# One kernel on all engines: where the norms' scales are made, softmax by pairs of token tiles, and new orders of work

**Profiler page.** How to read it: one execution, slowest core, us unless ns; L and a number is a source line. 1 busy time by engine, 2 the same in 40 slices (tenths; PEclk the granted TensorE clock), 3 DMA queues, 4 the chain that set the end, 5 groups by cost and what they waited for, 6 DMA issues and landing times. The chain is left out here.

```text
span 269.1 us, 4496 instructions; the slowest of 8 cores (267.5 to 269.3 us)
## 1 busy us (share of the span) xinstructions
PE 236.2 (88%) x1582; PEld 186.5 (69%) x1582; DVE 228.4 (85%) x367; ACT 175.8 (65%) x420; POOL 204.1 (76%) x108
## 2 busy tenths in 40 slices
PE   8899999787788988878988899979988978999994
PEld 3354677567566765767788698677857868889783
DVE  5567598889999999997989999767886899989972
ACT  2389999988898887991377457453456154466670
POOL 1010999879886889789969999934028979999994
PEclk9999999979999998899999999999999999999999
DMA  6935215552576363630000000000000000000002
GB/s 130 264 57 156 41 39 79 101 76 71 73 132 87 88 84 82 88 71 0 1 2 0 2 0 0 4 0 0 4 0 0 2 0 2 0 0 2 2 0 78
DMA packets 7651, 12.24 MB, mean 45 GB/s; under 512 B 749, under 2 KB 2925, under 8 KB 7502
## 3 DMA queue, kind: packets, MB, share of 16 engines
q1 hardware_dynamic: 7630, 11.97, 23.9%
HBM read 11.38 MB, written 0.59 MB: 44 GB/s over the span
## 5 line engine op out<-in xcount | busy, mean ns | idle before, releaser
L729 POOL TENSOR_TENSOR weighed<-hs,c_sb 128x1024 f32<-128x1024 f32 x32 | 76.7, 2407 | 22.2 <-DVE hs L928 17.4
L928 DVE TENSOR_TENSOR_SCAN hs<-d_a,bank 128x1024 f32<-128x1024 f32 x32 | 72.6, 2282 | 5.3 <-ACT d_a L1259 2.8
L1452 PE MATMUL bank<-late,q_arena 128*128 128x128 f32 (+2 forms) x356 | 48.6, 285 | 2.7 <-ACT q_arena L1392 1.1
L1452 PEld LDWEIGHTS bank<-late,q_arena 128*128 128x128 f32 x356 | 44.7, 192 | 8.6 <-issue 2.2
L1259 ACT ACTIVATE d_a<-q_arena,middle 128x511 f32<-128x511 f32 x64 | 41.9, 714 | 4.7 <-DVE hs L928 4.4
L1456 PEld LDWEIGHTS bank<-early,weighed 128*128 128x128 f32 x256 | 30.0, 147 | 12.4 <-POOL weighed L729 8.1
L1456 PE MATMUL bank<-early,weighed 128*128 128x128 f32 x256 | 35.2, 286 | 3.7 <-POOL weighed L729 3.7
L1456 PE MATMUL bank<-early,q_arena 128*128 128x128 f32 x296 | 35.2, 273 | 1.8 <-POOL q_arena L629 1.0
L1452 PE MATMUL bank<-q_arena,early 128*128 128x512 f32 (+2 forms) x76 | 34.0, 553 | 1.8 <-DVE hs L928 1.8
L1456 PEld LDWEIGHTS bank<-early,q_arena 128*128 128x128 f32 x296 | 32.8, 141 | 2.7 <-issue 2.3
L629 POOL TENSOR_TENSOR q_arena<-q_arena 128x2048 f32<-128x2048 f32 x8 | 32.7, 4101 | 0.7 <-ACT q_arena L1365 0.7
(11 more groups left out here) (192 smaller groups left out, 409.3 us busy)
## 6 DMA issues: line engine op xcount, KB each, us to landing
c_sb<-c_rows SPq DMA_DIRECT2D x32, 256.0 KB, 4.8
late<-in_late SPq DMA_DIRECT2D x1, 1029.0 KB
q_xin<-in_x SPq DMA_DIRECT2D x2, 256.0 KB, 6.4
out<-q_xa SPq DMA_DIRECT2D x4, 128.0 KB, 2.0
rows<-in_rows SPq DMA_DIRECT2D x1, 336.0 KB, 9.7
early<-in_early SPq DMA_DIRECT2D x1, 325.0 KB, 5.8
middle<-in_middle SPq DMA_DIRECT2D x1, 273.0 KB, 7.0
up<-in_up SPq DMA_DIRECT2D x1, 186.9 KB
```

The lines of the kernel that those rows point to most:

```text
L729: pool.tensor_tensor(weighed[:, k % 2, :, :], hs[:, k % 2, :, :], c_sb[:, k % C_SLOTS, None, :].broadcast_to([P, HALVES, TOK]), ALU.mult) \
L928: dve.tensor_tensor_scan(hs[:, k % 2, :, :].rearrange("p h t -> p (h t)"), d_a[:, k % 2, :, :].rearrange("p h t -> p (h t)"), input_of(g). ...
L1452: return pe.matmul(out, lhsT, rhs, start=start, stop=stop)
```

**Old kernel.**

| what | value |
| --- | --- |
| time, median of 3 runs | 271.33 us (271.31 to 271.55) |
| the profiled execution's own time | 271.21 us |
| its span (slowest core; all cores 267.5 to 269.3) | 269.3 us |
| TensorE (PE) busy | 236.2 us, 88% |
| VectorE (DVE) busy | 228.4 us, 85% |
| GpSimd (POOL) busy | 204.1 us, 76% |
| ScalarE (ACT) busy | 175.8 us, 65% |
| granted TensorE clock, slowest core | 0.987 of full speed |

**Computes.**

```python
x = x + mamba(layernorm(x))        # d_inner 256, 16 states, scan over 512 tokens
x = x + ffn(layernorm(x))          # ffn = the block below, its own x + ... inside
x = x + linear_attention(layernorm(x))
x = x + ffn(layernorm(x))

def _layernorm(x, eps=1e-05):
    return (x - mean(x)) / sqrt(var(x) + eps)

def _L0_ffn_ref(x, ...):
    h = _rmsnorm(x, gamma1)                               # eps 1e-06
    q, k, v = ...                                         # 16 heads of 8
    att = softmax(einsum('bthd,btgd->bthg', q, k) / sqrt(8))   # 16 x 16 for each token
    out = einsum('bthg,btgd->bthd', att, v)
    x = x + (out @ Wo + bo)
    h2 = _rmsnorm(x, gamma2)
    gate = softmax(h2 @ Wg + bg)                          # 8 experts
    return x + einsum('btd,edf,bte->btf', h2, We, gate)

# linear_attention ends in (y - mu) / sqrt(var + 1e-06) * gamma + beta
```

**Modification.**

1. **Scales of the norms.** Before, VectorE added the eps to the variance in an instruction of its own (`variance`, `norm2`), and either GpSimd raised it to -0.5 or ScalarE took exp(-0.5 ln). Now all scales are made by ScalarE straight from the moments, and the eps is the bias of the logarithm. GpSimd makes only the shifts (minus mean times scale) that ScalarE's normalizing needs.
2. **Softmax by pairs.** The subtraction of the maxima (`shift`), and the exponential (`prob`), take two token tiles in one instruction. The two score banks are now neighbours (`extra`, `extra + 1`), and v's bank is `high`. A product with v, or the next pair's scores, wait for a whole pair.
3. **New orders** of all four lists. Steps that change engine, by count: products of the probabilities with v (`pv`) 11 to 9 on GpSimd and 5 to 7 on VectorE; `m1.u:0` from GpSimd to VectorE; `m0.bu:4` from GpSimd to ScalarE; gated expert outputs, three net from VectorE to ScalarE; expert sums (`share`) 17 to 19 on GpSimd and two fewer on TensorE; `l0.nrm` from VectorE to ScalarE and `c1.scaled` the other way.

```diff
-                ring = (self.extra + 1, self.high)
+                ring = (self.extra, self.extra + 1)
...
-                self.v_bank = (self.extra, self.extra)
+                self.v_bank = (self.high, self.high)
...
-            def rsqrt(s, norm, at):
-                pool.wait_ge(s.var_ready.sem, NORM_OF[norm])
-                return pool.tensor_tensor(s.rstd[:, at:at + TILES], s.var[:, at:at + TILES], minus_half[:, 0:TILES],
-                                          ALU.pow)
...
+            def shifts(s, layer, columns_used=(0,)):
+                pool.wait_ge(s.var_ready.sem, NORM_OF[layer])
+                link(pool, s.pool_steps, pool.tensor_scalar(s.minus_mean[:, :], s.mv[:, :, 0], -1.0, None, ALU.mult))
+                pool.wait_ge(*scaled(s.number, layer))
+                for at in columns_used:
+                    ins = pool.tensor_tensor(s.shift[:, at:at + TILES], s.minus_mean[:, :], s.rstd[:, at:at + TILES], ALU.mult)
+                return ins
...
-            def variance(s, at, eps):
-                return dve.tensor_reduce(s.var[:, at:at + TILES], s.mv[:, :, 1:2 + eps:eps], AX.X, ALU.add)
...
                 if step == "shift":
...
+                    two = slice(2 * c, 2 * c + 2)
...
-                    score = score_of(b, s, p, c).rearrange("p (h g) -> p h g", g=H)
-                    link(dve, s.steps, dve.tensor_reduce(s.peak[:, c, :], score, AX.X, ALU.max))
-                    dve.tensor_tensor(s.prob[:, c, :].rearrange("p (h g) -> p h g", g=H), score,
-                                      s.peak[:, c, :, None].broadcast_to([P, H, H]), ALU.subtract) \
+                    score = bank[:, ring[0]:ring[1] + 1, 0:PAIRS].rearrange("p c (h g) -> p c h g", g=H)
+                    link(dve, s.steps, dve.tensor_reduce(s.peak[:, two, :], score, AX.X, ALU.max))
+                    dve.tensor_tensor(s.prob[:, two, :].rearrange("p c (h g) -> p c h g", g=H), score,
+                                      s.peak[:, two, :, None].broadcast_to([P, 2, H, H]), ALU.subtract) \
                         .then_inc(s["shifted"].sem, 1)
...
-            def rsqrt(s, norm, scale, var):
-
-                functions("natural_log_exp_and_others")
-                act.wait_ge(s.var_ready.sem, norm)
-                link(act, s.scalar_steps, act.activation(scale, var, ACT.Ln))
-                act.activation(scale, scale, ACT.Exp, scale=-0.5).then_inc(s.rstd_by_scalar.sem, 1)
+            def rsqrt(s, scale, n_eps, variance):
+
+                for n, at in enumerate(n_eps):
+                    ins = act.activation(scale[:, n * variance.shape[1]:(n + 1) * variance.shape[1]], variance, ACT.Ln, bias=eps[:, at:at + 1])
+                link(act, s.scalar_steps, ins)
+                act.activation(scale, scale, ACT.Exp, scale=-0.5).then_inc(s.rstd_ready.sem, 1)
...
-                    act.activation(s.prob[:, c, :], s.prob[:, c, :], ACT.Exp, scale=SCALE) \
+                    act.activation(s.prob[:, 2 * c:2 * c + 2, :], s.prob[:, 2 * c:2 * c + 2, :], ACT.Exp, scale=SCALE) \
```

More of the change, by code:

```diff
@@ L49 @@
+a0.share:0 a0.share:1 a0.share:2 a0.share:3 a0.share:4 a0.share:5 l0.shift a1.xx1 a1.share:0 l0.xb a1.share:2
+a1.share:4 a1.share:5 l1.xb c0.shift c0.qk:0 c0.qk:2 c0.qk:3 c0.pv:0 c1.shift c0.pv:3 c1.qk:1 c1.qk:3 c0.xx1 c1.pv:1
+c1.pv:2 c1.pv:3 c0.share:0 t1.xx1:0 c0.share:4 c0.share:5 c0.share:6 t1.xx1:1 t1.share:0 c0.share:7 t1.share:4
+t1.share:5 t1.share:6
 """
 VECTOR_PLAN = """
-m0.norm m0.nrm m0.taps m0.taps1 m1.norm m1.nrm m0.weights m0.rows m0.u:0 m0.u:1 m0.bx:0 m0.scan:0 m0.bx:1 m0.scan:1
@@ L52 @@
[L52 to L61, removed]
@@ L62 @@
-c1.shift:1 c1.score:3 c0.norm2 c1.shift:2 c0.logits c1.shift:3 c0.gate c0.gated:0 c1.total c1.rec c1.sum:0 c1.pv:3
-t1.o:0 c1.sum:2 c1.sum:3 t1.norm2:0 c0.gated:6 t1.o:1 t1.logits:0 t1.gate:0 t1.norm2:1 t1.gated:0 t1.gated:1
-t1.logits:1 t1.gate:1 t1.gated:4 t1.gated:6 c0.y:0 c0.y:1 t1.gated:7 t1.y:0 t1.y:1
+m0.norm m0.nrm m0.taps m0.taps1 m1.norm m1.nrm m0.rows m0.weights m0.u:0 m0.u:1 m0.bx:0 m0.scan:0 m0.bx:1 m0.scan:1
+m0.bx:2 m0.scan:2 m0.scan:3 m0.scan:4 m0.bx:5 m0.scan:5 m0.rows_low m0.scan:6 m0.scan:7 m0.bx:8 m0.scan:8 m0.scan:9
@@ new lines @@
+m0.scan:10 m0.bx:11 m0.scan:11 m1.u:0 m0.scan:12 m0.scan:13 m0.bx:14 m0.scan:14 m0.scan:15 m1.scan:0 m1.bx:1 m1.scan:1
+m0.gate m1.scan:2 m1.scan:3 m1.bx:4 m1.scan:4 m1.scan:5 a0.norm m1.scan:6 m1.bx:7 m1.scan:7 m1.scan:8 m1.scan:9
+m1.bx:10 m1.scan:10 m0.fold m1.scan:11 m1.scan:12 m1.bx:13 m1.scan:13 m0.fold_low m1.scan:14 m1.scan:15 a0.qk:0
+a0.qk:1 m1.gate a0.score:0 a0.shift:0 a0.qk:3 a1.norm a0.pv:1 a0.shift:1 a0.total a0.rec a0.pv:2 a0.sum:2 a1.qk:1 a0.o
+a1.score:0 a1.score:1 a1.shift:0 a0.logits a0.gate a1.score:3 a1.shift:1 a1.pv:1 a1.pv:3 a1.total a1.rec a1.sum:2
@@ new lines @@
+a1.sum:3 a1.o a0.y:0 a0.y:1 l0.norm a1.logits a1.gate a1.gated:0 a1.gated:1 l0.k l0.q l0.k_sum l0.v l0.kv a1.gated:4
+l0.out l0.xl c0.norm a1.gated:7 c0.scaled a1.y:0 a1.y:1 l1.norm l1.nrm c0.qk:1 l1.k l1.q l1.k_sum c0.score:1 l1.v
+c0.shift:0 l1.kv c0.pv:1 l1.out l1.xl c1.norm c0.shift:1 c1.scaled c0.total c0.pv:2 c0.rec c0.sum:2 c1.qk:0 c0.o
+c1.qk:2 c1.score:1 c1.shift:0 c1.score:3 c0.logits c1.shift:1 c0.gate c1.total c1.pv:0 c1.rec c1.sum:0 c1.sum:2 t1.o:0
+c0.gated:4 c1.sum:3 c0.gated:6 t1.o:1 t1.logits:0 t1.gate:0 t1.gated:0 t1.gated:1 t1.logits:1 t1.gated:2 t1.gate:1
@@ L65 @@
+t1.gated:4 t1.gated:5 c0.y:0 c0.y:1 t1.y:0 t1.y:1
 """
 SCALAR_PLAN = """
[L67 to L70, removed]
@@ L81 @@
-c1.prob:2 c1.prob:3 c0.gated:1 c0.gated:2 c0.gated:3 c1.rw c1.rt c0.gated:4 t1.x1:0 t1.squares:0 t1.x1T:0 c0.gated:5
-t1.rstd:0 c0.gated:7 t1.gate:0 t1.x1:1 t1.squares:1 t1.x1T:1 t1.rstd:1 t1.gated:2 t1.gate:1 t1.gated:3 t1.gated:5
+m0.rstd m0.nT m0.tap m0.conv:0 m0.conv:1 m0.z:0 m0.z:1 m1.rstd m0.dt_low m0.rows_hi m0.rates m0.soft:0 m0.soft:1 m1.nT
+m0.decay:0 m0.bt m1.tap m0.ut:0 m0.decay:1 m0.decay:2 m0.ut:1 m0.bu:3 m0.bu:4 m0.decay:3 m0.decay:4 m0.bu:6 m0.decay:5
+m1.conv:0 m1.conv:1 m0.rows_mid m0.gains m1.z:0 m1.z:1 m0.decay:6 m0.decay:7 m0.bu:9 m0.decay:8 m0.decay:9 m0.bu:10
@@ new lines @@
+a1.rstd a0.st:3 a1.scaled a0.prob:1 a1.hT a0.rw a1.q a1.k a0.rt a1.nrm a0.x1 a0.squares a0.rstd2 a0.x1T a1.v a1.prob:0
+a0.gate a1.st:2 a0.gated:0 a0.gated:1 a0.gated:2 a1.prob:1 a0.gated:3 a0.gated:4 a0.gated:5 a0.gated:6 a0.gated:7
+a1.rw a1.rt a1.x1 a1.squares a1.x1T l0.rstd a1.rstd2 l0.nrm l0.nT a1.gate l0.k_exp l0.q_exp l0.k_sq l0.k_rstd
+a1.gated:2 a1.gated:3 l0.kvo l0.out_rstd a1.gated:5 a1.gated:6 c0.rstd c0.hT l1.rstd c0.k c0.q l1.nT c0.nrm l1.k_exp
+l1.q_exp l1.k_sq l1.k_rstd c0.st:0 c0.v c0.prob:0 l1.kvo l1.out_rstd c0.st:2 c0.st:3 c1.rstd c0.prob:1 c1.hT c1.q c1.k
@@ L83 @@
+c0.rw c1.nrm c0.rt c1.v c0.x1 c0.squares c1.st:0 c0.x1T c0.rstd2 c1.prob:0 c1.st:2 c0.gate c1.prob:1 c0.gated:0
+c0.gated:1 c0.gated:2 c1.rw c0.gated:3 c0.gated:5 c1.rt t1.x1:0 t1.squares:0 t1.x1T:0 t1.rstd:0 c0.gated:7 t1.gate:0
+t1.x1:1 t1.squares:1 t1.x1T:1 t1.rstd:1 t1.gate:1 t1.gated:3 t1.gated:6 t1.gated:7
 """
 TENSOR_PLAN = """
-m0.turn m0.bias:0 m0.xi m0.conv:0 m0.z:0 m0.z:1 m0.xp m1.turn m0.dt:0 m0.dt:1 m0.b:0 m1.bias:0 m0.bt m0.ut:0 m0.b:1
-m1.xi m0.ut:1 m1.conv:0 m0.skip m0.y:0 m0.b:2 m1.z:0 m1.z:1 m0.but:3 m0.y:1 m0.but:4 m1.xp m0.b:5 m0.y:2 m1.dt:0
@@ L87 @@
[L87 to L101, removed]
@@ L102 @@
-t1.expert:2 t1.turn:1 c0.share:7 t1.logits:1 t1.expert:3 t1.expert:4 t1.expert:5 t1.expert:6 t1.expert:7 t1.share:1
-t1.share:2 t1.share:3 t1.share:6
+m0.turn m0.bias:0 m0.xi m0.conv:0 m0.z:0 m0.z:1 m0.xp m0.dt:0 m0.bt m0.dt:1 m1.turn m0.b:0 m1.xi m0.b:1 m0.ut:0
+m0.skip m1.bias:0 m0.b:2 m0.ut:1 m1.conv:0 m0.y:0 m0.but:3 m0.y:1 m0.but:4 m0.y:2 m0.b:5 m0.y:3 m1.z:0 m1.z:1 m0.y:4
+m0.but:6 m1.xp m0.but:7 m0.b:8 m0.y:5 m0.y:6 m0.but:9 m0.y:7 m0.but:10 m0.b:11 m0.y:8 m1.dt:0 m1.dt:1 m0.but:12 m0.y:9
@@ new lines @@
+m0.but:13 m0.y:10 m1.bt m0.b:14 m1.ut:0 m0.y:11 m1.ut:1 m0.but:15 m0.y:12 m1.but:0 m0.y:13 m0.y:14 m1.b:1 m1.skip
+m1.but:2 m0.y:15 m1.y:0 m1.but:3 m0.yt m1.y:1 m1.b:4 m0.out m1.y:2 m1.but:5 m1.but:6 m0.fold_w m1.y:3 m1.b:7 m1.y:4
+m1.y:5 m1.but:8 m1.but:9 m1.y:6 m0.fold_b m1.y:7 m1.b:10 m1.y:8 m1.but:11 m1.but:12 a0.turn m1.y:9 m1.b:13 m1.y:10
+m1.y:11 a0.q m1.but:14 m1.but:15 m1.y:12 a0.k m1.y:13 m1.y:14 a0.v m1.y:15 a0.score:1 m1.yt a0.back:1 m1.out
+a0.score:2 a0.score:3 a0.back:2 a0.back:3 a0.sum:0 a1.turn a1.q a1.k a0.rt a0.sum:3 a0.sum:1 a0.ot:2 a0.base1 a0.proj
@@ new lines @@
+a0.x1turn a1.v a0.logits a0.expert:0 a1.score:2 a0.expert:1 a1.back:2 a0.expert:2 a0.expert:3 a0.expert:4 a0.expert:5
+a0.expert:6 a1.sum:0 a0.expert:7 a0.share:6 a0.share:7 a1.rt a1.sum:1 a1.ot:2 a1.ot:3 a1.base1 a1.proj a1.x1turn
+a1.expert:0 a1.expert:1 a1.logits l0.turn a1.expert:2 l0.k l0.q a1.expert:3 l0.v a1.expert:4 a1.share:1 l0.kv l0.kvp
+l0.base l0.out a1.share:3 l0.fill:0 a1.expert:5 l0.fill:1 l0.fill:2 a1.expert:6 a1.expert:7 a1.share:6 a1.share:7
```

(31 more changed lines are left out.)

185 lines of the change are left out of this document (71 added, 114 removed).

**Effect.** Run time went up by 3.7%.

The changed kernel takes 281.74 us (median of 4 runs, 280.23 to 282.31) and the kernel before, on the same chip, 271.32 us (271.0 to 271.55). The ratio is 1.037, with a 95% interval of 1.032 to 1.043: clearly slower.

The account below looks back on a forecast made before the run. No single engine was taken to bound the kernel, VectorE coming nearest from the scans on and dependencies setting the pace from 175 us. Sum: 271.3 - 1.6 - 1.0 + 0.6, about 269.3 us, range 265.5 to 272.5 us.

Parts of the forecast that it names:

- VectorE's load: Whole kernel: fewer VectorE instructions, set against two more products with v and m1.u:0, were to save about 1.6 us net.
- shorter chains: In the gap from 175 us and the tail: each norm loses a hop through VectorE or GpSimd, 1 us less in all.
- The pairs: Softmax on VectorE: subtractions and maxima two tiles wide were to save about 2.7 us over eight pairs.
- The dropped reductions: Norms on VectorE: fifteen variance and norm2 instructions of an estimated 0.15 us fall away, 2.2 us less.
- Two more products with v: Attention on VectorE: two more such products were to cost 4.6 us, at 2276 ns each.
- three gated outputs fewer: Expert outputs on VectorE: three fewer were to save 2.0 us, at 683 ns each.
- ScalarE, which was to gain about 6 us: Whole kernel: ScalarE takes on about 6 us more work and has room, being 65% busy.
- The pairing: Attention: the first product with v waits for two score tiles, and the second pair's scores for the first's shift; 0.6 us charged.
- the strongest way to the other side: All four attention passes: pairing empties VectorE between pairs, 1 us extra waiting each, about 273 us; no chance of its own.
- GpSimd some 12 us lighter: Whole kernel: four powers and two products leave GpSimd, some 12 us net, mostly idle time, but probabilities times v ready earlier.

**Why the prediction was wrong.**

The prediction was 269.3 us, 265.5 to 272.5 us, with a chance of 0.21 for a slower kernel; the kernel took 281.7 us, 10.4 us more than before.

**The main cause.** TensorE's granted clock falls to 0.81 at about 35 us and stays there for 158 us. The new order of the scan stage brings it about: the kernel before with only the scan stage reordered fell on 30 of 40 cores, against 10 of 104 with its own order on the same chip. With zeros as the mamba layer's input of the changed kernel, and every instruction the same, the clock stayed up on 80 of 80 cores of that chip and the time was 273.05 us, 0.45% above the kernel before where no core of it fell; the span of a core with the fall and of one without it differ by 8.9 us (277.1 against 268.2 us). The fall goes with the convolution of sequence 1, eight matmuls of 128x512 in a row (3.6 us): when that run was moved 3.9 us earlier the fall came 4.6 us earlier, and with zeros in only these eight matmuls the clock stayed up on 28 of 32 cores of another chip and the time was 273.7 us. That this run is the trigger is strongly suggested by these and not proven, as the changed kernel on real data was not measured on that other chip.

**The step that failed: the sum took TensorE's speed as given.** The prediction named VectorE as nearest to the limit, summed up VectorE's load and some waits, and had no term for a clock that the change could lower; that term stood at nothing and came out at about 9 us. The rows of the kernel before showed TensorE at 1.00 and busy 84 to 89% of each stretch. A matmul that takes 12% longer (159 against 142 ns in the same 154 us) turns that into 93%, and TensorE takes over from VectorE: in the stretch from 60 to 100 us it is busy 38.69 of 40 us, and VectorE 35.39 us.

**The sum apart from the clock.** Less VectorE work, shorter chains and a charge for the pairs were to give 2.0 us less, 0.7%. With the clock up, on zeros, the changed kernel was 0.45% slower than before and not faster. So the sum was off by some 3 us here as well: 271.32 us and 0.45% are 272.5 us, at the edge of the range.

**VectorE's load, 1.6 us less expected.** Measured: 228.4 to 227.7 us busy, 0.7 us less; the instructions' own durations, which overlap a little, add up to 2.2 us less (244.3 to 242.1 us). So the size was about right. The pairs came out nearly as reckoned: 692 + 688 ns for a pair against 2 x (425 + 418) ns, 2.4 us over eight pairs where 2.7 us were expected. The dropped reductions were nineteen and took 3.0 us, where fifteen and 2.2 us were reckoned. Two more products with v (4.5 us) and three gated outputs fewer (2.1 us) came out as counted. ScalarE, which was to gain about 6 us, gained 8.2 us (175.8 to 184.0 us).

**The shorter chains (one hop less for each norm), 1.0 us expected.** They did not show. Before the clock falls the changed schedule is already late at the first scan, which starts at 25.17 us instead of 23.30 us on core 0 of each, and 1.4 us later by the median of the eight cores. One more load of ScalarE's function tables stands ahead of the first decays. ScalarE's timeline in the changed kernel:

```profile
16.01 1.28 ACT L1125 ACT_TABLE_LOAD   x1
17.30 0.30 ACT L1130 ACTIVATE q_rstd<-q_mv,eps 128x4 f32<-128x4 f32 x1
17.63 0.21 ACT L1132 ACTIVATE q_rstd<-q_rstd 128x4 f32<-128x4 f32 x1
...
19.55 1.28 ACT L1125 ACT_TABLE_LOAD   x1
20.85 1.09 ACT L1209 ACTIVATE q_arena<-bank 128x512 f32<-128x512 f32 x2
...
22.44 1.28 ACT L1125 ACT_TABLE_LOAD   x1
23.74 1.33 ACT L1219 ACTIVATE d_a<-q_arena,middle 128x511 f32<-128x511 f32 x2
```

Three loads stand here between 16 and 24 us; before, there were two, at 17.18 and 19.85 us, and the first decay began at 21.88 us instead of 23.74 us. It is tempting to blame the scale of sequence 1, which ScalarE now makes at 17.30 us where an idle GpSimd took 1.04 us for a power. But the kernel before with only the scan stage reordered keeps that power on GpSimd and has three loads too, at 18.69, 20.49 and 23.38 us, and its first scan starts at 26.10 us. So the third load comes with the new order of ScalarE's steps, in which other exponentials (`m0.rates`) now stand ahead of the softplus; in the changed kernel the scale uses the load that those need. On zeros, with the clock up, the delay at sequence 1's first attention norm is 1.3 to 2.0 us (134.47 us against 133.17 and 132.44 us on two cores of the kernel before), and most of it is won back: the spans of these cores are 268.2 us against 268.4 and 267.5 us.

**The pairing, 0.6 us charged, and 273 us as the strongest way to the other side.** In the changed kernel VectorE waits only 2.1 us ahead of all pair maxima, and 0.4 us of that is left with zeros and the clock up (0.6 us before the change). GpSimd does wait for the pairs' exponentials, 7.2 us with the clock up where it was 0.7 us, but it is busy for only 69% of the span. The danger was real with other lists: the new code with the old lists took 303.5 us, with TensorE waiting 3.56 us for one pair. So this rival, 1 us of waiting for VectorE in each of four passes, did not come true; that the schedule with the clock up comes near its 273 us is chance.

**GpSimd some 12 us lighter, mostly turned into idle time.** Right: 204.1 to 192.7 us busy, and no gain came of it.

**What stays open.** Why the clock falls behind that run in the new order and less often in the old one. The kernel before stands close to the same edge: it fell on no core where the result was measured, on 10 of 104 cores of a chip A, and on 56 of 56 of a chip B, where it took 283.3 us. Moving the convolution of the changed kernel to an earlier place did not help (30 of 48 cores of A), while moving the skip product, a neighbouring run of sixteen matmuls, ahead of it in the kernel before did (none of 32 cores of B, 271.06 us). VectorE was busy 2.29 of the run's 3.60 us there and 3.46 us in the changed kernel, which fits, but a core with 2.85 us fell as well, and this was not tried alone. How the changed kernel would fare on B, where the kernel before falls too, was not measured either: the ratio of 1.037 holds where it was measured.

**What to carry to other kernels.**

When an all-core kernel keeps TensorE, VectorE, ScalarE and GpSimd busy together, read the granted clock of every core in every run, ahead of any wait: here a level of 0.81 for 158 us cost 8.9 us, more than all the instructions saved, and a run on zeros with the same instructions told the schedule's worth from the clock's. Look for the longest unbroken run of wide matmuls ahead of the fall, and try the order of its neighbours on more than one chip. When ScalarE's steps are put in a new order, count its table loads: each took 1.28 us here, and three instead of two stood ahead of the first scan. And before a delay is blamed on an instruction that moved, look at a run in which only the order changed.
